# Another order of loads and of work in the opening of a cross-attention kernel

**Profile.** The page is one execution under the profiler, slowest core; times in us unless marked ns, Lnnn a source line. Parts: engine busy times, 40 slices in busy tenths (PEclk is TensorE's granted clock), DMA queues, the critical chain, the costliest instruction groups (busy, mean ns, idle before and its releaser), DMA issues.

```text
span 63.5 us, 1233 instructions; the slowest of 8 cores (62.3 to 63.5 us)
## 1 busy us (share of the span) xinstructions
PE 52.5 (83%) x381; PEld 41.4 (65%) x381; DVE 47.5 (75%) x107; ACT 40.4 (64%) x86; POOL 36.6 (58%) x58
## 2 busy tenths in 40 slices
PE   2999995599999999999996999899999999930000
PEld 2787983487997698596793795794976966600000
DVE  3688269975932999999999499599797799988000
ACT  4990063701968999999999999996669745300000
POOL 4778564999996009980019991381671898484000
PEclk9999999999999999999999999999999999998555
DMA  0686999999720000000000000002002002222500
GB/s 0 159 133 191 312 307 313 281 312 299 148 63 10 0 0 0 0 0 0 5 0 5 10 0 0 0 5 81 1 0 88 5 1 82 82 93 88 163 23 4
DMA packets 3772, 5.19 MB, mean 82 GB/s; under 512 B 432, under 2 KB 2224, under 8 KB 3760
## 3 DMA queue, kind: packets, MB, share of 16 engines
q1 hardware_dynamic: 3760, 5.05, 27.8%
HBM read 4.00 MB, written 1.05 MB: 79 GB/s over the span
## 4 chain that ended last, share of the span: by engine, by line
PE 53%; ACT 21%; DVE 11%; issue 6%; POOL 1%; DVEq 0%; POOLq 0%; ACTq 0%
PE sc L893 11%; PE sc L757 9%; PE p_w L919 8%; ACT probs L500 5%; PE sc L819 4%; PE p_v L935 4%; ACT q_mask L456 3%; PE p_w L769 3%; PE p_q L935 3%; ACT q_max L490 3%; PE p_v L793 3%; PE p_q L793 3%; ACT guess L510 2%; DVE k_hi L609 2%; ACT q_mask L435 2%
## 5 line engine op out<-in xcount | busy, mean ns | idle before, releaser
L313 POOL TENSOR_TENSOR k_hi<-kT_hi,head_rows 64x512 fp32r<-64x512 f32 x7 | 7.5, 1071 | 9.7 <-PE sc L893 8.2
L635 DVE TENSOR_REDUCE row_max<-sc 128x16 f32<-128x1024 f32 x7 | 8.6, 1225 | 1.8 <-PE sc L819 1.7
L500 ACT ACTIVATE probs<-sc 128x512 f32<-128x512 f32 x16 | 9.1, 592 | 1.2 <-PE sc L893 0.9
L313 POOL TENSOR_TENSOR k_lo<-kT_lo,head_rows 64x512 fp32r<-64x512 f32 x8 | 8.5, 1058 | 1.5 <-DVE kT_lo L588 1.0
L490 ACT ACTIVATE q_max<-sc 64x256 fp32r<-64x256 f32 x16 | 6.1, 379 | 4.4 <-PE sc L860 4.2
L757 PE MATMUL sc<-neg_max 128*128 128x256 f32 x16 | 6.5, 580 | 1.3 <-DVE neg_max L567 1.3
L819 PEld LDWEIGHTS sc<-k_hi,q_mask 128*128 128x128 f32 x32 | 4.3, 188 | 4.2 <-issue 2.7
L819 PE MATMUL sc<-k_hi,q_mask 128*128 128x256 f32 x32 | 5.8, 305 | 1.2 <-DVE q_mask L621 1.0
L359 POOL TENSOR_TENSOR rstd<-var_eps,neg_half 128x1 f32<-128x1 f32 x6 | 3.3, 551 | 6.0 <-DVE var_eps L685 5.8
L893 PE MATMUL sc<-q_mask,k_hi 128*128 128x256 f32 x32 | 6.7, 292 | 0.0
L893 PE MATMUL sc<-q_max,k_lo 128*128 128x256 f32 x32 | 6.4, 283 | 0.0
(11 more groups left out here) (88 smaller groups left out, 119.6 us busy)
## 6 DMA issues: line engine op xcount, KB each, us to landing
xT<-x_t SPq DMA_DIRECT2D x4, 256.0 KB, 6.3
x_in<-x SPq DMA_DIRECT2D x4, 256.0 KB, 7.6
out<-y SPq DMA_DIRECT2D x8, 128.0 KB, 2.5
cT<-ctx_t SPq DMA_DIRECT2D x2, 128.0 KB, 4.3
wk_sb<-wk SPq DMA_DIRECT2D x1, 256.0 KB, 4.2
wq_sb<-wq SPq DMA_DIRECT2D x1, 256.0 KB, 5.6
wv_sb<-wv SPq DMA_DIRECT2D x1, 256.0 KB, 6.5
wo_sb<-wo SPq DMA_DIRECT2D x1, 256.0 KB, 7.0
```

What stands on the lines that cost most here:

```text
L313: return pool.tensor_tensor(to, kT[r, :, b % PB, :].bitcast(F32).unsqueeze(2).to_broadcast([r.stop - r.start, NG, HH, BK]), head_rows[r, : ...
L500: last = act.activation(probs[u % 2][:, half * 2:half * 2 + 2, :], sc[u % 2][:, half, :].rearrange("p (c s) -> p c s", c=2), ACT.Exp, scal ...
L635: dve.tensor_reduce(row_max[u % 2][:, kb, :], sc[u % 2][:, :, :].rearrange("p h (r c) -> p (h r) c", c=BK), AX.X, ALU.max).then_inc(s_max_ ...
```

**Starting point.**

| | before |
|---|---|
| median of 3 runs | 65.14 us (65.04 to 65.46) |
| the profiled execution's own time | 65.45 us |
| its span on the slowest core | 63.5 us |
| spans of the 8 cores | 62.3 to 63.5 us |
| PE busy | 52.5 us (83%) |
| DVE busy | 47.5 us (75%) |
| ACT busy | 40.4 us (64%) |
| POOL busy | 36.6 us (58%) |
| 16 to 20 us | PE busy 4.00 of 4.00 us, ACT 3.42 |
| 20 to 40 us | PE busy 19.23 of 20 us, ACT 19.12, DVE 18.16 |

**Task.**

```python
qs = (q @ wq).reshape(Bq, Lq, H, HD).transpose(0, 2, 1, 3)    # 32 x 256 queries, D = 256, 16 heads of 16
ks_ = (k @ wk).reshape(Bq, Lk, H, HD).transpose(0, 2, 1, 3)   # 256 keys
vs = (v @ wv).reshape(Bq, Lk, H, HD).transpose(0, 2, 1, 3)
scores = jnp.einsum('bhqd,bhkd->bhqk', qs, ks_) / jnp.sqrt(jnp.float32(HD))
scores = jnp.where(mask[:, None, :, :], -jnp.inf, scores)
attn_w = jax.nn.softmax(scores, axis=-1)
attn = jnp.einsum('bhqk,bhkd->bhqd', attn_w, vs)
attn = attn.transpose(0, 2, 1, 3).reshape(Bq, Lq, H * HD)
out = attn @ wo + q
mu = jnp.mean(out, axis=-1, keepdims=True)
var = jnp.mean((out - mu) ** 2, axis=-1, keepdims=True)
return (out - mu) / jnp.sqrt(var + EPS) * gamma + beta
```

**Patch.** ACT, and no longer SP (the sync engine), issues the loads of `wk` and `wq`, ahead of its table load. On SP the load of the second `xT` moves ahead of that of `m_look`. `WARM` goes from 6 to 4 and `FILL` from 2 to 3. DVE computes the rest of the keys (`rest_k`) ahead of its share of `k_hi`. POOL waits for that share (`s_k_first`) ahead of `spread_lo(0, 1)`. TensorE projects the queries of batch 1 ahead of the transpose of the look's row.

```diff
-    WARM = 6
-    FILL = 2
+    WARM = 4
+    FILL = 3
...
             load_ctx(0, 0)
-            sp.dma_start(wk_sb[:, :, :], wk).then_inc(s_wk, 16)
             load_xT(0)
-            sp.dma_start(wq_sb[:, :, :], wq).then_inc(s_wq, 16)
             load_mask(0)
+            load_xT(1)
             sp.dma_start(m_look[:, :], mask_t[1:GROUPS].rearrange("g c r -> (g c r)")
                          .rearrange("(p f) -> p f", p=P)).then_inc(s_look_in, 16)
-            load_xT(1)
             sp.dma_start(wv_sb[:, :, :], wv).then_inc(s_wv, 16)
...
             pool.wait_ge(s_k_first_too, 1)
+            pool.wait_ge(s_k_first, 1)
             spread_lo(0, 1)
...
         def _(act):
+            act.dma_start(wk_sb[:, :, :], wk).then_inc(s_wk, 16)
+            act.dma_start(wq_sb[:, :, :], wq).then_inc(s_wq, 16)
             act.preload_act_table_set("natural_log_exp_and_others")
...
+            rest_k(1, 0, 0)
             r = HALF[0]
             dve.wait_ge(s_const, N_HEAD_ROWS)
             dve.wait_ge(s_kT_hi, 1)
...
                               ALU.mult).then_inc(s_k_first, 1)
-
-            rest_k(1, 0, 0)
...
             max_first(0)
+            project_q(1)
             pe.wait_ge(s_const, N_MAIN)
             pe.wait_ge(s_kT_lo, 1)
             pe.wait_ge(s_look, 1)
             pe.transpose(p_w[1][0:1, 0:P], least_row[:, :], ident[:, :]).then_inc(s_look_turned, 1)
-            project_q(1)
             project_v(1, 0, 0)
```

**Effect.** The kernel now needs 0.87% more time.

The changed kernel takes 65.66 us (median of 20 runs) against 65.11 us for the kernel before (also 20). The ratio is 1.0087, with a 95% interval of 1.0056 to 1.0118: slower by 0.4 to 0.8 us. 65.3 us had been forecast, with 64.5 to 65.9 as the range.

The account below looks back on a forecast made before the run. The first work behind the branch, which needs neg_max, was taken to set the end. 1.1 us gained, 0.5 spent in FILL, 1.0 lost in the look: 0.3 to 0.4 later, less a little; 65.3 us, range 64.5 to 65.9.

Parts of the forecast that it names:

- what sets the end: From 16 us TensorE and ACT are almost never idle; moving the first work behind the branch moves the end as much.
- what the opening gains: Before the look: kT_hi 1.1 us sooner, wk there at 5.0 us; first scores 0.5 us sooner, at 10.9 us.
- The third turn: Added turn of FILL zeros on TensorE behind the key projection: costs 0.5 us of the 1.1 gained.
- the look's detour: Look's transpose behind second query projection: verdict 0.4 us later, neg_max at 15.4 instead of 15.0 us; 1.0 us lost.
- The sum 10.9 + 0.71 + 1.97 + 0.27: First scores' start plus durations up to the look's transpose on TensorE: 13.9 us, with the reduction at 13.95.

Follow-up runs that it names:

- the kernel with both edits: Changed kernel with TensorE's old order put back and POOL's spread of the second batch's keys moved behind the first neg_max; ratio to before 0.9887 (0.9829 to 0.9946).

**Why the prediction was right, and where it missed.**

**Right: what sets the end.** It said that the work behind the branch begins with neg_max, and that a shift there moves the end by as much. From the transpose of neg_max to the last scale every core takes 42.7 to 42.8 us in both kernels, and the 0.37 us by which that transpose comes later on the mean of the cores is there at the end as 0.44 us.

**Right in the number, partly by luck: what the opening gains.** The copy of the projected keys (kT_hi) was forecast 1.1 us sooner, with the landing of wk as the limit, and the first scores 0.5 us sooner, because a turn of zeros is added behind the projection. Measured, on the mean of the cores: 1.13 and 0.60 us. But wk landed at 4.32 us on the mean, not at 5.0, and on seven of the eight cores it was there before TensorE was done with its zeros. The projection began 1.44 us sooner (4.83 instead of 6.27 us) and then took longer, 1.56 instead of 1.25 us up to the copy. The same eight matmuls on the slowest core of each kernel, before and after:

```profile
6.53 1.36 PE L769 MATMUL p_w<-cT,wk_sb 128*128 128x128 f32 x8
...
5.04 2.03 PE L769 MATMUL p_w<-cT,wk_sb 128*128 128x128 f32 x8
```

More of them began 0.21 us apart instead of 0.11; the granted clock stands at 1.00 in both stretches, and the cause stays open. So the forecast 1.1 came out of two differences that it did not have: 1.44 - 0.31 = 1.13. The reason for the smaller gain at the first scores was only partly named. The third turn was not the limit on cores 5 and 6, where the queries began when wq landed (8.25 and 7.96 us), 1.24 and 0.69 us after the last turn of zeros.

**Missed: the size of the look's detour.** The look is the test by which all engines choose the program for one key block; its verdict stands ahead of neg_max. The transpose of the look's row, behind the second query projection, was put at 13.9 us (its end), and the verdict 0.4 us later than before. It ended at 13.47 us on the core that the forecast resembles most, with the first scores at 10.92 us, and the verdict came at 13.83 us, the same as before. The sum 10.9 + 0.71 + 1.97 + 0.27 added the durations of groups of matmuls that overlap in the pipeline: the projection's matmuls began 0.55 us after those of the first scores, not 0.71, and the transpose 1.73 us after them, not 1.97. The two overlaps make up the 0.4 us. The detour cost 0.54 us on the mean of the cores (0.60 gained at the first scores, 0.06 left at the verdict), not 1.0. With TensorE's old order put back alone, the time from the first scores to the verdict fell from 2.90 to 2.48 us.

**Missed: POOL's product beside neg_max.** The prediction let neg_max take the 0.17 us of the kernel before. Beside the detour, which the prediction had counted, this is the main cause of the slower time: POOL, whose queue hangs on the keys, is about as much sooner as they are (1.18 us against 1.13), and now it spreads the second batch's keys (`k_hi`, two products of 1.03 us) just when DVE writes neg_max. neg_max ends with the product: it takes 0.75 us on the mean, against 0.26 before, +0.49 us. With POOL's products moved behind neg_max and all else as changed, neg_max took 0.17 or 0.18 us on every core and the ratio to the kernel before fell from 1.0087 to 0.9943 (0.9890 to 0.9996). With POOL's products moved ahead in the kernel before, which touches none of the change, neg_max took 1.00 us on four to six cores and the ratio rose to 1.0169 (1.0097 to 1.0242) (a part of that ratio may be a load that landed late on one core).

So two costs stand against the 0.60 us: the detour, with 0.54, takes back nearly all of it, and the collision, with 0.49, makes the kernel slower. That would be 0.43 us; 0.06 of it didn't show, as in the kernel before TensorE itself came to the transpose of neg_max 0.06 us after it could have begun. Either cost alone would have left the kernel about as fast as before: with TensorE's old order put back alone the transpose began at 14.98 us, and with POOL's products moved alone at 15.09, against 15.13 before and 15.50 in the changed kernel. With both undone the ratio was 0.9887 (0.9829 to 0.9946). The forecast of 65.3 us had the right sign, but it charged 0.4 us that the detour didn't cost, and left out the 0.49 us of the collision. That these two are nearly equal, so that the shift of about 0.4 us in neg_max's transpose came out, is luck.

The Trainium skill has the rule, in "SBUF — State Buffer", section "Who interferes with whom": DVE and GpSimd (POOL) share a port pair, and whoever issues first has it for the whole instruction, while the other fully blocks. That holds for a DVE instruction in a mode that uses two ports, which `tensor_scalar` can enter, and for one with two inputs in SBUF against a GpSimd instruction that reads SBUF. neg_max is a `tensor_scalar`; no run here shows its mode. The traces agree where POOL runs a product of two inputs (neg_max ended within 0.04 us of POOL's product on all eight cores of the changed kernel), and for the other direction as well: on core 1 of the kernel before, DVE's own product of the first keys, of two inputs, began at 7.04 us and took 0.68 us, and POOL's, begun at 7.12, took 1.51 us; where POOL came first, POOL's took 1.04 and DVE's 1.56 us.

**What to carry to other kernels.**

When a change moves an engine's queue in time, list what that engine will now run beside the short instructions of the critical path; for POOL beside DVE, a 0.17 us instruction can take 1.05 us. Work of POOL that has slack is best put behind the short DVE instruction that another engine is waiting for, by a semaphore. And add up a chain of matmul groups by the differences of their starts, not by their durations: here the durations gave 0.4 us too much, all of the loss that was forecast.

**What the runs showed of the hardware.**

POOL's mask rows (one 8-bit input, 64 x 512 written, two of about 1.5 us each) did not always hold neg_max. In the kernel before, neg_max began 2.26 or 2.27 us into the pair on six cores, 0.7 us into the second instruction, and took 0.17 us. Where it began 2.47 to 2.90 us into the pair, on eight cores of four of the traces, it ended with the pair, 0.03 us behind it. The timeline of core 2 of the kernel with both edits:

```profile
11.30 3.06 POOL L337 TENSOR_SCALAR q_mask<-m_in 64x512 fp32r<-64x512 uint8 x2
...
13.77 0.62 DVE L649 TENSOR_SCALAR neg_max<-row_max 128x16 f32<-128x16 f32 x1 [1.02 <-issue]
```

It began 2.47 us in and ended at 14.39 us, with the pair's end at 14.36. So on these six cores of the kernel before neg_max got past by its phase: there, both the mask rows and neg_max follow from the keys, at a fixed distance. The kind of POOL's instruction matters too: neg_max that began 0.76 us into a product (core 7 of the changed kernel) was held to the product's end and took 0.31 us. By the section of the Trainium skill cited above, a `tensor_scalar` that uses both ports would be held to the end of a mask row as well; the six cores at 0.17 us don't agree. Spans on POOL are rough in this profile, and which part of POOL's instruction holds DVE was not tried.
